# A recurrent state held once, with its two products on row and column halves of TensorE's array

## The edit

The state is held once: heads 0 to 7 on partitions 0 to 63, heads 8 to 15 on partitions 64 to 127, so 128 by 512 instead of 128 by 1024. Its float16 high and low parts are two layers of one tile. `int` becomes, for each chunk, six matmuls of 64 rows: three for each half of the heads, alternating between rows 0 to 63 and rows 64 to 127 of the array, into two banks. `st` becomes six matmuls of 64 output columns, alternating between output partitions 0 to 63 and 64 to 127 of one bank. The decay, the sum, the copy and the split of the state are each done once per chunk for 512 columns instead of twice, and `vw` is held for both halves. The steps of the lists move with it (22 ring steps instead of 24), and the queries are stored in three forms instead of two.

```diff
 PE_STEPS = """
-bc xp0 xp1 F0 qk cs F1 xp2 xp3 F2 F3 F4 G F5 D0 D1 D2 int00 int01 F6 F7 D3 D4 D5 itr00 F8 F9 itr01 D6 st00 F10
-D7 F11 st01 D8 z00 int10 z01 D9 itr10 F12 F13 int11 D10 itr11 st10 F14 D11 z10 z11 F15 D12 O0 D13 D14 st11 D15
+bc xp0 xp1 F0 qk cs F1 xp2 xp3 F2 F3 F4 G F5 D0 D1 D2 int00 int01 F6 F7 D3 D4 D5 itr00 F8 F9 itr01 D6 F10
+D7 F11 st0 D8 z00 z01 D9 int10 int11 itr10 F12 F13 D10 itr11 F14 D11 z10 z11 F15 D12 O0 D13 D14 st1 D15
 O1
...
 POOL_STEPS = """
-sd00 sd01 vw00 vw01 sd10 vw10 sd11 vw11
+sd0 vw00 vw01 vw10 sd1 vw11
...
-        vw = sb("vw", [P, 2, 512], F16)
-        state = sb("state", [P, DI])
-        stateK = sb("stateK", [P, DI], F16)
+        vw = sb("vw", [P, 2, 2, 512], F16)
+        state = sb("state", [P, 512])
+        state16 = sb("state16", [P, 2, 512], F16)
...
-                    elif k == "int":
-                        c, hf = at
-                        pe.wait_ge(state_ready, (i + 1) * 4 + 2 * c + hf - 1)
-                        o = bank(i, s)
-                        products(o[:, :], [(qK[:, c, :], stateK[:, hf * 512:(hf + 1) * 512]),
-                                           (q_low[:, c, :], stateK[:, hf * 512:(hf + 1) * 512])]).then_inc(ring_filled, 1)
+                    elif k == "int" and at[1] == 0:
+                        c = at[0]
+                        pe.wait_ge(state_ready, (i + 1) * 2 + c)
+                        o = [bank(i, f"int{c}{hf}") for hf in range(2)]
+                        for n, (q, u) in enumerate(((q_high, 0), (q_low, 0))):
+                            for hf in range(2):
+                                rows = slice(hf * NS, (hf + 1) * NS)
+                                nc.tensor.matmul(o[hf][:, :], q[rows, c, :], state16[rows, u, :], start=n == 0, stop=False)
+                        for hf in range(2):
+                            rows = slice(hf * NS, (hf + 1) * NS)
+                            nc.tensor.matmul(o[hf][:, :], q_less[rows, c, :], state16[rows, 1, :], start=False, stop=True).then_inc(ring_filled, 1)
...
                     elif k == "st":
-                        c, hf = at
-                        pe.wait_ge(vw_ready, (i + 1) * 4 + 2 * c + hf + 1)
+                        c = at[0]
+                        pe.wait_ge(vw_ready, (i + 1) * 4 + 2 * c + 2)
                         pe.wait_ge(k_ready, i + 2)
                         o = bank(i, s)
-                        products(o[:, :], three(lambda u: k16[:, u, c, :, :].rearrange("p e n -> p (e n)"), lambda u: vw[:, u, :])).then_inc(ring_filled, 1)
+                        for n, (uk, uv) in enumerate(((0, 0), (0, 1), (1, 0))):
+                            for hf in range(2):
+                                ins = nc.tensor.matmul(o[hf * NS:(hf + 1) * NS, :], k16[:, uk, c, :], vw[:, hf, uv, :], start=n == 0, stop=n == 2)
+                        ins.then_inc(ring_filled, 1)
...
                     elif k == "sd":
-                        c, hf = at
-                        n = 2 * c + hf
+                        c = at[0]
                         pool.wait_ge(act_emptied, (i + 1) * NR_ACT + emptied("cs"))
-                        pool.wait_ge(state_ready, (i + 1) * 4 + n - 1)
-                        half = state[:, hf * 512:(hf + 1) * 512].rearrange("p (h d) -> p h d", d=HD)
-                        pool.tensor_tensor(half, half, bcast(dec3[:, 2, c, 8 * hf:8 * hf + 8], HD), ALU.mult).then_inc(state_faded, 1)
+                        pool.wait_ge(state_ready, (i + 1) * 2 + c)
+                        heads = state[:, :].rearrange("p (h d) -> p h d", d=HD)
+                        pool.tensor_tensor(heads, heads, bcast(dec_state[:, c, :], HD), ALU.mult).then_inc(state_faded, 1)
```

More of the change, by code:

```diff
@@ L62 @@
 sv3 F4 th3 F5 de00 de01 de02 H4 H5 mh00 dr03 mh01 de03 F6 F7 mh02 H6 vh00 H7 mh03 F8 dr10 F9 de10 H8 H9 vh01
-dr11 mh10 de11 sh00 dr12 ssq0 dr13 mh11 de12 de13 F10 F11 mh12 z00 vh10 H10 H11 sh01 mh13 F12 z01 F13 yh00
-yh01 vh11 ssq1 xh0 z10 H12 H13 xh1 F14 yh10 z11 sh10 H14 yh11 F15 H15 sh11
+dr11 mh10 de11 dr12 ssq0 sh0 dr13 mh11 de12 de13 F10 F11 mh12 z00 vh10 H10 H11 mh13 F12 z01 F13 yh00
+yh01 vh11 ssq1 xh0 z10 H12 H13 xh1 F14 yh10 z11 H14 yh11 F15 H15 sh1
 """.split()
@@ L67 @@
 bc fin elu cv0 cv1 F0 kl tl0 F1 tl1 L0 L1 qk F2 F3 cv2 cv3 L2 G tl2 L3 F4 tl3 F5 dec00 dec01 dec02 L4 ml00 L5
-ml01 dec03 F6 F7 ml02 int00 L6 vl00 ml03 L7 F8 lna F9 itr00 dec10 int01 st00 L8 itr01 vl01 ml10 L9 sl00 dec11
-st01 ssq0 ml11 dec12 dec13 F10 F11 int10 ml12 L10 z00 L11 vl10 sl01 ml13 F12 itr10 lnb int11 z01 yl00 itr11
-F13 yl01 lnc vl11 ssq1 L12 z10 L13 st10 F14 yl10 z11 L14 xl0 yl11 F15 xl1 L15 st11 sl10 sl11
+ml01 dec03 F6 F7 ml02 int00 L6 vl00 ml03 L7 F8 lna F9 itr00 dec10 int01 L8 itr01 vl01 ml10 L9 dec11
+st0 ssq0 sl0 ml11 dec12 dec13 F10 F11 int10 ml12 L10 z00 L11 vl10 ml13 F12 itr10 lnb int11 z01 yl00 itr11
+F13 yl01 lnc vl11 ssq1 L12 z10 L13 F14 yl10 z11 L14 xl0 yl11 F15 xl1 L15 st1 sl1
 """.split()
 POOL_STEPS = """
-sd00 sd01 vw00 vw01 sd10 vw10 sd11 vw11
+sd0 vw00 vw01 vw10 sd1 vw11
 """.split()
@@ L573, in peaks @@
                     nc.vector.tensor_scalar(row3[:, 2, :], row3[:, 2, :], glob[:, 16:17], 1.0 / PEAK, ALU.mult, ALU.mult)
-                    nc.vector.tensor_copy(scal[0:NS, 9:10], scal[0:NS, 5:6])
-                    nc.vector.tensor_scalar(scal[NS:P, 9:10], scal[NS:P, 5:6], 1.0 / LOW, None, ALU.mult)
+                    nc.vector.tensor_scalar(S_Q, S_K, 1.0 / LOW, None, ALU.mult)
                 undo = 1.0 / (PEAK * XN_SCALE)
@@ L763, in program @@
         kq = sb("kq", [P, NT, 3 * NS])
-        k16 = sb("k16", [P, 2, NT, 2, NS], F16)
+        k16 = sb("k16", [P, 2, NT, NS], F16)
         csT = neg[0:NH, :, :].rearrange("h t n -> h (t n)")[:, 0:NT * P].rearrange("h (t s) -> h t s", t=NT)
@@ L767, in program @@
         kT = sb("kT", [NS, 2, NT, P], F16)
-        qK = sb("qK", [P, NT, P], F16)
+        q_high = sb("q_high", [P, NT, P], F16)
+        q_less = sb("q_less", [P, NT, P], F16)
         q_low = sb("q_low", [P, NT, P], F16)
-        dec3 = sb("dec3", [P, 3, NT, NH])
+        decays = sb("decays", [P, 2 * NT * NH + NT * NH // 2])
+        dec2 = decays[:, 0:2 * NT * NH].rearrange("p (a t h) -> p a t h", a=2, t=NT)
+        dec_state = decays[:, 2 * NT * NH:].rearrange("p (t h) -> p t h", t=NT)
         Gm = sb("Gm", [P, NT, P])
@@ L783, in program @@
         M_hi = [x.rearrange("p (h s) -> p h s", h=4) for x in [kq_h] + [M_flat[q][:, 512:1024] for q in range(3)]]
-        v_hi = [vw[:, n, :] for n in range(2)]
+        v_hi = [vw[:, n, 0, :] for n in range(2)]
         v_lo = [halves(cv[n].rearrange("p c t -> p (c t)"), 512) for n in range(2)]
@@ L970, in body @@
                         for j in range(NT):
-                            ins = products(o[:, j * P:(j + 1) * P], [(kT[:, 0, j, :], qK[0:NS, j, :]), (kT[:, 0, j, :], q_low[0:NS, j, :]),
-                                                                     (kT[:, 1, j, :], qK[0:NS, j, :])])
+                            ins = products(o[:, j * P:(j + 1) * P], [(kT[:, 0, j, :], q_high[0:NS, j, :]), (kT[:, 0, j, :], q_low[0:NS, j, :]),
+                                                                     (kT[:, 1, j, :], q_high[0:NS, j, :])])
                         ins.then_inc(ring_filled, 1)
-                    elif k == "int":
-                        c, hf = at
-                        pe.wait_ge(state_ready, (i + 1) * 4 + 2 * c + hf - 1)
-                        o = bank(i, s)
-                        products(o[:, :], [(qK[:, c, :], stateK[:, hf * 512:(hf + 1) * 512]),
-                                           (q_low[:, c, :], stateK[:, hf * 512:(hf + 1) * 512])]).then_inc(ring_filled, 1)
+                    elif k == "int" and at[1] == 0:
[9 more added lines that the diff above has]
+                            nc.tensor.matmul(o[hf][:, :], q_less[rows, c, :], state16[rows, 1, :], start=False, stop=True).then_inc(ring_filled, 1)
                     elif k == "itr":
@@ L1015, in _ @@
             act.sem_inc(act_emptied, NR_ACT)
-            for s, k in ((h_high, KF), (y_high, 4), (gate_ready, KF), (vT_ready, 4), (exps_done, 1), (ln_done, 1), (ssq_ready, NT), (tap_done, 4), (M_exp, 8), (M_high, 8), (v_high, 4), (qk_high, 1), (k_high, 1), (vw_high, 4), (state_high, 4)):
+            for s, k in ((h_high, KF), (y_high, 4), (gate_ready, KF), (vT_ready, 4), (exps_done, 1), (ln_done, 1), (ssq_ready, NT), (tap_done, 4), (M_exp, 8), (M_high, 8), (v_high, 4), (qk_high, 1), (k_high, 1), (vw_high, 4), (state_high, 2)):
                 act.sem_inc(s, k)
@@ L1073, in body @@
                         act.wait_ge(dve_emptied, i * NR_DVE + emptied("int11"))
-                        nc.scalar.activation(qK[:, :, :].rearrange("p t s -> p (t s)"), o[:, 0:NT * P], ACT.Copy, scale=S_Q)
+                        nc.scalar.activation(q_high[:, :, :].rearrange("p t s -> p (t s)"), o[:, 0:NT * P], ACT.Copy, scale=S_K)
```

(55 more changed lines are left out.)

## The computation

```python
att = jnp.einsum('bhcsn,bhctn->bhcst', qc, kc) * jnp.exp(logdec)
y_intra = jnp.einsum('bhcst,bhctp->bhcsp', att, vc)
total = cs[..., -1]
k_scaled = kc * jnp.exp(total[..., None, None] - cs[..., None])
states = jnp.einsum('bhcsn,bhcsp->bhcnp', k_scaled, vc)
def step(h, inp):
    d, s = inp
    return (d[..., None, None] * h + s, h)
_, h_prev = jax.lax.scan(step, jnp.zeros_like(s_t[0]), (d_t, s_t))
y_inter = jnp.einsum('bhcsn,bhcnp->bhcsp', qc * jnp.exp(cs)[..., None], h_prev)
```

## The kernel as it stood

| | before |
|---|---|
| time, median of 3 runs | 1849.84 us (1848.89 to 1850.25) |
| the profiled execution, its own time | 1850.16 us |
| its span in the trace | 1848.4 us |
| TensorE (PE) busy | 1796.3 us, 97% |
| VectorE (DVE) busy | 1393.5 us, 75% |
| ScalarE (ACT) busy | 1223.7 us, 66% |
| GpSimd (POOL) busy | 306.0 us, 17% |
| share of TensorE in the chain that ended last | 90% |

### Its profile

How to read it: one execution, slowest core, us unless ns; L and a number is a source line. 1 busy time by engine, 2 the same in 40 slices (tenths; PEclk the granted TensorE clock), 3 DMA queues, 4 the chain that set the end, 5 groups by cost and what they waited for, 6 DMA issues and landing times.

```text
span 1848.4 us, 37420 instructions
## 1 busy us (share of the span) xinstructions
PE 1796.3 (97%) x13746; PEld 1241.9 (67%) x13746; DVE 1393.5 (75%) x2859; ACT 1223.7 (66%) x2582; POOL 306.0 (17%) x270
## 2 busy tenths in 40 slices
PE   5779999999999999999999999999999999999998
PEld 2336767676766768676766758677666757676675
DVE  5987867869586877858686877958676786958686
ACT  7967848576584848666584847667584857667483
POOL 0000212203030211203021221203021220303021
PEclk9999999999999999999999999999999999999999
DMA  8111223121312322131312323131322213131232
GB/s 326 69 69 38 66 58 76 36 76 45 81 47 59 80 47 76 38 80 42 89 47 58 81 40 79 36 78 47 84 55 58 81 33 75 43 81 47 64 75 58
DMA packets 217581, 125.74 MB, mean 68 GB/s; under 512 B 179662, under 2 KB 180790, under 8 KB 216886
## 3 DMA queue, kind: packets, MB, share of 16 engines
q1 hardware_dynamic: 216870, 122.30, 24.9%
q10 hardware_dynamic: 528, 1.05, 0.2%
HBM read 72.18 MB, written 8.65 MB: 44 GB/s over the span
## 4 chain that ended last, share of the span: by engine, by line
PE 90%; DVE 5%; DMA 1%; ACT 1%; issue 1%; SPq 1%; DVEq 1%; ACTq 0%
PE bank L912 88%; DMA big<-in_L_ffn_W_down_dram 1%; DVE wug L624 1%; DVE wi L666 1%; PE bank L728 1%; PE bank L729 0%; DVE big L509 0%; ACT big L460 0%; DVE wo L675 0%; SPq L873 0%; PE bank L717 0%; DVE wd L509 0%; DVE big L510 0%; ACT wi L464 0%; DVE wd L510 0%
## 5 line engine op out<-in xcount | busy, mean ns | idle before, releaser
L912 PE MATMUL bank<-pair,wug 128*128 128x256 f16 x6144 | 699.8, 273 | 0.0
L912 PEld LDWEIGHTS bank<-pair,wug 128*128 128x128 f16 x6144 | 596.4, 98 | 90.2 <-issue 3.4
L912 PE MATMUL bank<-wd,h 128*128 128x512 f16 x1536 | 360.2, 379 | 0.0
L1185 POOL TENSOR_TENSOR state<-state,dec 128x512 f32<-128x512 f32 x64 | 84.2, 1325 | 1066.6 <-ACT neg L1100 806.1
L912 PEld LDWEIGHTS bank<-wd,h 128*128 128x128 f16 x1536 | 149.1, 98 | 160.5 <-DVE h L1243 0.2
L1232 DVE SCALAR_TENSOR_TENSOR pair<-pair,conv 128x256 f32<-128x256 f32 x384 | 193.2, 548 | 79.8 <-ACT pair L1048 69.9
L912 PE MATMUL bank<-wi,pair 128*128 128x512 f16 (+1 forms) x1152 | 200.9, 329 | 3.1 <-DVEq L1345 3.1
L912 PE MATMUL bank<-pair,wi 128*128 128x256 f16 x1536 | 173.9, 274 | 0.0
L1114 ACT ACTIVATE Mx<-Mx,cs_own 128x128 f32<-128x128 f32 x512 | 162.2, 388 | 7.3 <-DMA Mx<-cs_rows 6.7
L912 PEld LDWEIGHTS bank<-wi,pair 128*128 128x128 f16 x1152 | 100.8, 98 | 98.0 <-issue 3.9
L912 PEld LDWEIGHTS bank<-pair,wi 128*128 128x128 f16 x1536 | 150.3, 98 | 17.6
(11 more groups left out here) (253 smaller groups left out, 2718.5 us busy)
## 6 DMA issues: line engine op xcount, KB each, us to landing
Mx<-cs_rows SPq DMA_DIRECT2D x128, 256.0 KB, 3.6
pair<-in_L_attn_u_dram SPq DMA_DIRECT2D x17, 512.0 KB, 3.6
Mx<-in_L_attn_u_dram SPq DMA_DIRECT2D x16, 512.0 KB, 3.8
out_dram<-Mx SPq DMA_DIRECT2D x16, 512.0 KB, 2.8
big<-in_L_ffn_W_down_dram SPq DMA_DIRECT2D x2, 2048.0 KB, 17.3
wug<-in_L_attn_in_proj_w_dram SPq DMA_DIRECT2D x2, 2048.0 KB, 13.2
pair<-in_L_ffn_W_gate_dram SPq DMA_DIRECT2D x4, 1024.0 KB, 5.0
pair<-in_L_ffn_W_up_dram SPq DMA_DIRECT2D x3, 1024.0 KB, 16.1
```

What stands on the lines that cost most here:

```text
L912: ins = nc.tensor.matmul(out, lhsT, rhs, start=first and n == 0, stop=last and n == len(pairs) - 1)
L1185: pool.tensor_tensor(half, half, bcast(dec3[:, 2, c, 8 * hf:8 * hf + 8], HD), ALU.mult).then_inc(state_faded, 1)
```

## Measured

Run time stayed within half a per cent, down by 0.36%.

| | before | after |
|---|---|---|
| time, median of 7 runs | 1850.25 us (1848.89 to 1851.07) | 1843.46 us (1842.2 to 1844.0) |
| span of the profiled execution | 1848.4 us | 1841.7 us |
| VectorE busy | 1393.5 us | 1354.7 us |
| GpSimd busy | 306.0 us | 279.6 us |
| share of TensorE in the chain that ended last | 90% | 62% |

The ratio is 0.9964, with a 95% interval of 0.9952 to 0.9975: 6.8 us faster, where 15 us were forecast.

The account below looks back on a forecast made before the run. TensorE was taken to bound the kernel: 1850 us, less 28 for paired matmuls, plus 12 for array switches, gives 1834 us, put at 1835 for a small wait. The range was 1822 to 1852 us.

Parts of the forecast that it names:

- the pairs run side by side: In both products with the state, six matmuls paired on array halves take 0.64 us each, saving 0.87 us a chunk, 27.8 us.
- The switches between whole and split array: Entering and leaving the split array costs TensorE about 0.09 us each way, 0.18 us a product, 11.6 us in all.
- 32 x 0.36: Total switch cost on TensorE: 32 chunks, two products a chunk at 0.18 us each, given as 11.6 us.
- The new order should do no harm: In TensorE's step order, at least two other full steps lie between the new state and its next use.
- 1 us for waits: On TensorE, issuing the pairs together can leave a small wait, so 1834 us was put at 1835.
- the other engines have slack: Halved state work on GpSimd, VectorE and ScalarE is worth nothing, unless it removes a wait not seen.
- only TensorE's own time moves the end: From 180 us to 1845 us TensorE is busy 1663.14 of 1665 us, and no other engine is near that.
- the strongest rival: Pairs not side by side: state product grows 0.43 us a chunk, switches stay, 25 us more, 1875 us; slower 0.17.

## Afterwards

### Why the prediction was wrong in size and right in direction

**Main cause.** The change took 0.84 us a block off TensorE, but in the middle of each block VectorE and ScalarE could not follow, and TensorE waited out 0.62 us of it. With two of three refinement steps of the inverse square roots left out and GpSimd's decay back between its second and third product, the same matmuls ran without any wait in 104.06 us a block; the changed kernel takes 104.68 us and the kernel before 104.90 us. The difference of 0.62 us makes 9.9 us over 16 blocks. GpSimd's order alone left the block at 104.68 us, so the roots made the difference, and the same cut of VectorE's work in the kernel before left its block at 104.90 us. In the block read here (104.52 us) the two waits, 0.16 us before `itr10` (the second chunk's product within the chunk, first half of the heads) and 0.31 us before D12, make up the distance to 104.06 us.

**That the pairs run side by side** was right. Six matmuls in pairs on the two halves take three slots of 0.22 us, on row halves and on column halves. The Trainium skill, TensorEngine Tiling (Array Packing), section Key Properties, says that tiles operate independently; the trace agrees, with two matmuls of 0.38 us starting and ending together.

**The switches between whole and split array** were right at 0.09 us each, 0.18 us a product. For the product with the state, the last full matmul starts at 1033.14 and the first pair at 1033.45, 0.31 us instead of the 0.21 to 0.22 us of a slot; the step alone spans 0.76 us to the next full one, 0.85 us with the entry, against 0.87 us before. So this half of the change gains 0.02 us a chunk: the slot saved is spent on the switches. The new state takes 0.77 us, 0.87 us with the entry, against 1.28 us before, and nearly all of the gain is here. Together 0.43 us a chunk, 0.86 us a block, 13.8 us in all, where 16 had been forecast; a slot of a pair is 0.22 us and not 0.213, which accounts for most of the rest. (The forecast's 32 x 0.36 is 11.5 and not 11.6, which changes nothing.) When the product was placed right after another step of 64-row matmuls, two switches fell away and TensorE's stretch was 0.21 us shorter. The same section of the Trainium skill says that a change of tiling mode drains TensorE. The trace agrees at these places: a gap of 0.09 to 0.10 us stood on both sides of step G and of the two products, and none between G and the product placed right behind it.

**"The new order should do no harm"** is the step that failed. It looked at TensorE's distance from a new state to its next use, and not at what VectorE does meanwhile, and it left 1 us for waits where 9.9 us came. It rests on the other step that failed, that the other engines have slack and that only TensorE's own time moves the end. That was read from VectorE's average of 75%. In the block of the changed kernel read here VectorE is busy for 17.77 of the 19.88 us from 1067.48 to 1087.36, where the instructions follow each other without a wait, and for 7.13 of the 16.49 us from there to the end of the block.

Before the change VectorE finished the operand of D12 at 1092.07 us and D12 began at 1092.52: 0.45 us in hand. The two rows, from VectorE's and from TensorE's timeline of the kernel before:

```profile
1091.64 0.43 DVE L1243 TENSOR_TENSOR h<-pair,h 128x256 f16<-128x256 f32 x1
...
1092.52 1.46 PE L912 MATMUL bank<-wd,h 128*128 128x512 f16 x6
```

Take the stretch from `itr10` to D12. The change took 1.08 us of TensorE's work out of it: a state product of 0.65 us, and half of the product with the state, 0.43 us, which now stands ahead of `itr10`. VectorE's run of steps from its read of the product with the state to that operand became only 0.81 us shorter, 19.88 us (1067.48 to 1087.36) for 20.69 (1071.38 to 1092.07). And it starts later beside TensorE's work, as the product with the state now comes behind z01 and D9 and VectorE waits for it: 0.01 us behind the start of `itr10`, which itself was 0.16 us late, where it had been 0.41 us ahead. That is 0.42 + 1.08 - 0.81 = 0.69 us against 0.45 us in hand. The missing 0.24 us, with 0.07 us from the end of the operand to the start of D12, are the wait of 0.31 us. VectorE's timeline of the changed kernel at both ends of that run:

```profile
1067.48 0.69 DVE L1286 TENSOR_TENSOR pair<-bank,decays 128x512 f32<-128x512 f32 x1 [0.63 <-PE bank L986]
...
1086.36 0.28 DVE L228 TENSOR_SCALAR pair<-pair 128x1 f32<-128x1 f32 x1
1086.71 0.16 DVE L230 SCALAR_TENSOR_TENSOR pair<-pair 128x1 f32<-128x1 f32 x1
1086.94 0.42 DVE L1253 TENSOR_TENSOR h<-pair,h 128x256 f16<-128x256 f32 x1
```

The operand is done right behind a root of small dependent instructions, and D12 starts at 1087.43. Two more edges of the new order showed up. ScalarE's copy of the state waits 1.85 us for the joint sum, and from there ScalarE works back to back to its read of z00, which ends at 1067.33. And with `int11` ahead of `itr10` in the ring, `itr10` takes just that bank. The row of the copy, from ScalarE's timeline of the changed kernel:

```profile
1060.10 0.63 ACT L1100 ACTIVATE state<-state 128x512 f16<-128x512 f32 x1 [1.85 <-DVE state L1303]
```

**What the strongest rival said**, no pair side by side and 1875 us, did not happen: six half matmuls take 0.84 us, with 0.22 us from pair to pair.

**Moving the waits did not remove them.** With GpSimd's old order alone the kernel took 1842.26 us, with the second chunk's product with the state between z00 and z01 1844.4 us, with both 1843.57 us. Each time the wait turned up at another place, for VectorE's low part of h, its split of the state, or its read of a bank. With the first chunk's product right behind G, two switches fewer, the block took 104.71 us. That is what an engine at its limit looks like, not one unlucky dependency.

**Luck in the number.** The direction came for its reason, 0.22 us a block. But of the 6.8 us measured only 3.1 us come from the fourteen blocks between the starts of block 2 and block 16. Over half of it lies at the two ends, and no step of the prediction gave that.

**What stays open.** 2.75 us are there when the second block starts (266.78 instead of 269.53 us), and 0.85 us come after the start of the last. In the profiled execution of the kernel before, TensorE's granted clock was 0.83 in the window from 160 to 170 us, and its first block took 106.55 instead of 104.90 us; in that of the changed kernel the clock was 1.00 and the first block took 104.86. That is 1.7 us of the 2.75. It does not go with the change: the kernel before with shortened roots had 1.00 there and 104.89 us, and the changed kernel with shortened roots 0.83 and 105.69 us, where its other blocks take 104.06. What set the clock in that window, and whether the change has a part in the rest, is not shown.

### What to carry to other kernels

When a change makes the bounding engine faster in one stretch, compare the moment at which each other engine delivers with the moment at which it is needed there. The slack at that point (0.45 us here) is what the stretch can lose beyond what the other engine loses in it, as long as that engine starts no later, whatever its average busy share. Here splitting the array paid by the slots saved minus two switches of about 0.1 us: three slots for six paid 0.41 us, three for four 0.02 us. Putting steps of the same form beside each other is worth the switches only if TensorE does not wait for the time afterwards.

### What the runs showed of the hardware

VectorE and GpSimd slowed each other down. The timeline of both engines in the changed kernel, where GpSimd's third product, no longer behind a decay, came to lie over VectorE's last work before the new state:

```profile
1054.02 0.42 DVE L1253 TENSOR_TENSOR h<-pair,h 128x256 f16<-128x256 f32 x1
...
1056.25 1.49 POOL L1184 TENSOR_TENSOR pair<-v 128x512 f32<-128x512 f16 x1 [5.93 <-DVE vw L1307]
1056.63 1.38 DVE L1253 TENSOR_TENSOR h<-tg,h 128x256 f16<-128x256 f32 x1
...
1057.88 1.04 POOL L1187 TENSOR_TENSOR vw<-pair,decays 128x512 f32<-128x512 f32 x1
1058.11 1.36 DVE L1272 TENSOR_TENSOR Mx<-Mx,Gm 128x512 f32<-128x512 f32 x1
1058.88 1.49 POOL L1189 TENSOR_TENSOR pair<-pair,row 128x512 f32<-128x512 f32 x1
```

The same subtraction takes 0.42 us alone and 1.38 us under GpSimd's instruction: it ends 0.27 us after that one ends at 1057.74. The next VectorE product, 0.69 us alone, takes 1.36 us. GpSimd's last row takes 1.49 us here and 1.04 us at 1074.30. The Trainium skill, SBUF — State Buffer, section SBUF: two separate sides, says that a VectorE instruction with two SBUF inputs and a GpSimd one that reads SBUF exclude each other, the first to start blocking the other; the trace agrees: the slowed subtraction ends only after GpSimd's instruction has ended, by less than its own 0.42 us.

With the product with the state placed right behind G, the trace shows matmuls of the two steps, all of 64 rows, starting among each other: one of the product's first pair began at 1025.07, before G's last at 1025.17, although it stands behind it in the program. The next block shows the same, at 1129.38 and 1129.49. Whether the array or the trace has this order is not settled.
